# A graph network's edge loop: weights and thirds made tile by tile instead of for two tiles at once

**Profile.** How to read it: one execution, slowest core, us unless ns; L and a number is a source line. 1 busy time by engine, 2 the same in 40 slices (tenths; PEclk the granted TensorE clock), 3 DMA queues, 4 the chain that set the end, 5 groups by cost and what they waited for, 6 DMA issues and landing times. The chain is left out here.

```text
span 1414.5 us, 21581 instructions
## 1 busy us (share of the span) xinstructions
PE 1287.8 (91%) x6399; PEld 757.2 (54%) x6409; DVE 1057.7 (75%) x1927; ACT 745.6 (53%) x1942; POOL 784.9 (55%) x812
## 2 busy tenths in 40 slices
PE   5877899899997989999695999999999999985998
PEld 2434677444444569999662444444444444442443
DVE  8797788582117389999534999999999999974033
ACT  1333455100001269889553888888888888850100
POOL 0485999167750023610156888888888888810000
PEclk9999899999998899999897999999999999997999
DMA  8725990200000300060027454554545445301001
GB/s 243 67 82 141 58 29 2 53 11 16 16 13 0 120 6 7 11 88 1 13 83 221 141 158 151 153 156 144 162 143 157 152 152 156 107 1 68 0 21 39
DMA packets 102033, 118.22 MB, mean 84 GB/s; under 512 B 51865, under 2 KB 84313, under 8 KB 101921
## 3 DMA queue, kind: packets, MB, share of 16 engines
q1 hardware_dynamic: 83905, 45.24, 18.4%
q0 software_dynamic: 18016, 71.60, 16.5%
HBM read 96.23 MB, written 11.81 MB: 76 GB/s over the span
## 5 line engine op out<-in xcount | busy, mean ns | idle before, releaser
L690 POOL DMA_INDIRECT records<-recs,place_i x136 | 141.0, 1037 | 129.9 <-POOLq L938 54.7
L1538 POOL DMA_INDIRECT far<-far_rows,far_node x150 | 167.3, 1115 | 45.5 <-issue 25.3
L1684 ACT ACTIVATE far<-far,recs 128x128 f32<-128x128 f32 x450 | 138.6, 386 | 0.0
L1114 PE MATMUL sum_ps<-wx,early_weights 128*128 128x65 f32 x1024 | 123.4, 274 | 0.0
L1114 PEld LDWEIGHTS sum_ps<-wx,early_weights 128*128 128x128 f32 x1024 | 120.2, 193 | 0.7
L502 POOL TENSOR_SCALAR hot_i<-iota_row,il 128x128 f32<-128x128 bf16 x125 | 108.3, 883 | 13.6 <-DVE il L522 10.5
L812 PE MATMUL gcn_ps<-pair,hs 128*128 128x512 f32 x256 | 110.3, 592 | 3.2 <-DVE hs L887 3.2
L1583 PE MATMUL near_ps<-near_parts,hot_t 128*128 x450 | 89.8, 338 | 13.2 <-DVE hot_t L1711 13.2
L1673 ACT ACTIVATE pair<-f_ps,recs 128x256 f32<-128x256 f32 x150 | 72.2, 482 | 55.7 <-PE s_ps L1617 55.7
L277 POOL DMA_INDIRECT sorted_pairs<-pairs,spot x52 | 64.4, 1238 | 63.5 <-DVE spot L363 48.0
L579 PE MATMUL built_ps<-hot_i,hot_j 128*128 128x256 f32 x400 | 96.8, 385 | 1.7 <-ACT hot_i L513 1.6
(11 more groups left out here) (339 smaller groups left out, 3109.4 us busy)
## 6 DMA issues: line engine op xcount, KB each, us to landing
places<-local_rows SPq DMA_DIRECT2D x75, 64.0 KB, 3.8
pair<-zeros SPq DMA_DIRECT2D x1, 4352.0 KB, 19.1
s_all<-s_rows SPq DMA_DIRECT2D x8, 512.0 KB, 8.1
records<-empty_record SPq DMA_DIRECT2D x1, 2925.0 KB, 58.8
far<-far_rows,far_node POOLq DMA_INDIRECT x150, 4.6
recs<-in_edge_attr SPq DMA_DIRECT2D x1, 2176.0 KB, 25.8
records<-recs,place_i POOLq DMA_INDIRECT x136, 2.2
w_gcn<-in_L_gnn_W_gcn SPq DMA_DIRECT2D x2, 1024.0 KB, 9.0
```

The costliest lines, as they stand in the source:

```text
L690: c.nc.gpsimd.indirect_dma_start(c.rows[:, :], bass.IndirectOffsetOnAxis(ap=c.place_i[:, t:t + 1], axis=0), c.recs[:, t, :], None).then_in ...
L1114: last = nc.tensor.matmul(sum_ps[b % 2][:, h // 4, at:at + DH + 1], prob_t[:, n % PS, k, :], wx[:, k, h, :], start=(k == 0), stop=(k == NB ...
L1538: nc.gpsimd.indirect_dma_start(far[:, u % UNROLL, k, :], None, c.far[:, :], bass.IndirectOffsetOnAxis(ap=far_node[:, t:t + 1], axis=0)) \
L1684: last = nc.scalar.activation(far[:, r, k, m * MUL:(m + 1) * MUL], far[:, r, k, (4 + m) * MUL:(5 + m) * MUL], ACT.Copy, scale=c.recs[:, u ...
```

**Old kernel.**

| What | Value |
|---|---|
| median of 3 runs (lowest, highest) | 1415.71 us (1414.86, 1422.83) |
| profiled execution: its time, its span | 1416.37 us, 1414.5 us |
| PE busy | 1287.8 us, 91% |
| VectorE busy | 1057.7 us, 75% |
| ScalarE busy | 745.6 us, 53% |
| GpSimd busy | 784.9 us, 55% |
| `thirds` (into messages_1 and messages_2, x50) | 90.9 us, 1819 ns each |
| `weigh` (x75) | 90.6 us, 1208 ns each |

**Task.**

```python
w = ssp(edge_attr @ W_f1) @ W_f2 * (ssp(s0 @ W_s1) @ W_s2)
w1, w2, w3, w4 = jnp.split(w, 4, axis=-1)
x0e, x1e = split_irreps(x[edge_src])
sh0, sh1 = (edge_sh[:, 0], edge_sh[:, 1:4])
out0 = w1 * x0e * sh0[:, None] + w4 * (jnp.einsum('eum,em->eu', x1e, sh1) / jnp.sqrt(3.0))
out1 = w2[:, :, None] * x0e[:, :, None] * sh1[:, None, :] + w3[:, :, None] * x1e * sh0[:, None, None]
edge_feat = merge_irreps(out0, out1)
out = jax.ops.segment_sum(edge_feat, edge_dst, num_segments=old_x.shape[0])
```

**Patch.** VectorE's `weigh` becomes two instructions, one for each tile, each behind the two filter copies of its tile; each counts one up on the weights' semaphore, which now counts tiles. GpSimd's `thirds` becomes two instructions, each behind its tile's weights; the second signals the thirds. TensorE's `filters` and VectorE's `messages` wait for the tiles of a whole group, as before.

```diff
             def thirds(u):
 
                 b, r = u % 2, u % UNROLL
-                pool.wait_ge(weights_ready, u + 1)
                 freed(pool, sums_ready, u, RING)
-                nc.gpsimd.tensor_tensor(
-                    msg[u % RING][:, :, 1:4, :], far[:, r, :, 4 * MUL:].rearrange("p k (m v) -> p k m v", m=3),
-                    weight[:, b, :, 2:3, :].to_broadcast([P, TPS, 3, MUL]), ALU.mult).then_inc(thirds_ready, 1)
+                for k in range(TPS):
+                    pool.wait_ge(weights_ready, u * TPS + k + 1)
+                    last = nc.gpsimd.tensor_tensor(
+                        msg[u % RING][:, k, 1:4, :], far[:, r, k, 4 * MUL:].rearrange("p (m v) -> p m v", m=3),
+                        weight[:, b, k, 2:3, :].to_broadcast([P, 3, MUL]), ALU.mult)
+                last.then_inc(thirds_ready, 1)
...
             def filters(u):
                 pe.wait_ge(soft_shifted, u + 1)
-                freed(pe, weights_ready, u, 1)
+                freed(pe, weights_ready, u, 1, TPS)
...
             def weigh(u):
 
                 b = u % 2
-                dve.wait_ge(filter_out, (u + 1) * 2 * TPS)
                 dve.wait_ge(filtered, u + 1)
-                nc.vector.tensor_tensor(weight[:, b, :, :, :],
-                                        weight[:, b, :, :, :], s_ps[:].rearrange("p k (a v) -> p k a v", a=4),
-                                        ALU.mult).then_inc(weights_ready, 1)
+                for k in range(TPS):
+                    dve.wait_ge(filter_out, u * 2 * TPS + 2 * k + 2)
+                    nc.vector.tensor_tensor(weight[:, b, k, :, :], weight[:, b, k, :, :],
+                                            s_ps[:, k, :].rearrange("p (a v) -> p a v", a=4),
+                                            ALU.mult).then_inc(weights_ready, 1)
...
-                dve.wait_ge(weights_ready, u + 1)
+                dve.wait_ge(weights_ready, (u + 1) * TPS)
                 freed(dve, sums_ready, u, RING)
```

**After the run.** The kernel now needs 1.1% more time.

The changed kernel takes 1436.16 us (median of 4 runs, 1431.67 to 1443.01) beside 1417.31 us before (median of 4, 1414.86 to 1422.83): 18.85 us more, a ratio of 1.0111 with a 95% interval of 1.0078 to 1.0144.

A forecast was written before the change was run, and what follows sets the result against it. The prediction took GpSimd to set the pace of the steady loop, 6.52 us a turn. One more GpSimd instruction at about 0.15 us in 75 turns adds 11 us: 1415.7 + 11 = 1427 us, range 1412 to 1441 us.

The forecast's parts named there:

- a fixed price of 0.15 us a turn: GpSimd's split thirds: one more instruction per turn, partly overlapped, costs about 0.15 us, over 75 turns 11 us.
- The outcome called likeliest, within 1%: Whole kernel: time within 1% of before, chance 0.50, against 0.38 for slower and 0.12 for faster by over 1%.
- An earlier first tile gives nothing: Steady loop, GpSimd's thirds: GpSimd is still adding when the first tile's weights arrive, so having them earlier gains nothing.
- VectorE has slack: VectorE's weights: two instructions take 1.34 instead of 1.21 us, but VectorE appears to wait for GpSimd anyway.
- GpSimd sets the pace, with only short gaps at issue and no wait for another engine: Steady edge loop before the change: GpSimd alone sets the 6.52 us turn, pausing only briefly at issue.
- The way to the other side: VectorE's L1758 slips between the halves, GpSimd's gathers go undisturbed, each turn gains 0.2 us net; about 1405 us.

The follow-up runs named there:

- the delay: Against the changed kernel, VectorE first copies 256 elements of near_ps into a spare buffer ahead of every product; 1431.76 us beside 1419.26 us, ratio 1.0076.

**Why the time came out at 1436 us: right in direction and range, two terms missed.**

**Direction and range held, the range in part by luck.** The forecast was 1427 us, 1412 to 1441; 1436.16 us was measured, 18.85 us more than before where about 11 had been forecast. The forecast's sum had one term, a fixed price of 0.15 us a turn. It left out two of opposite sign, a hold-up of 0.46 us a turn and a gap of 0.27 us that vanished. Without the vanished gap the thirds' 0.60 us in each of 75 turns would have been 45 us, by this estimate about 1461 us and outside the range. The outcome called likeliest, within 1%, is not ruled out: the ratio is 1.0111, its interval 1.0078 to 1.0144.

**The main cause of the rise is the split of GpSimd's thirds, in two parts.** With the thirds alone in two instructions, the weights still made as one, the kernel took 1439.51 us beside 1419.26 (ratio 1.0113), as much as the whole change (1.0111); with the weights alone in two, 1419.55 beside 1419.26 (0.9996).

- *A fixed price of one more GpSimd instruction, about 0.14 us a turn.* It was forecast at 0.15. Cutting GpSimd's second addition in two instead, in the kernel before, raised the turn from 6.52 to 6.65 us and the time by a ratio of 1.0062.
- *A hold-up of the second half, 0.46 us a turn, which the forecast left out of its sum.* There the two engines keep each other out of the memory, as the traces read. VectorE's message multiplication (two inputs in SBUF, as the thirds have) comes up while the first half runs. When that half ends it goes ahead of the second half, which then takes 1.46 us instead of 1.00. When a copy of 0.41 us was added to VectorE's turn, so that the multiplication came up only in the second half, the two halves fell from 2.42 to 1.96 us and the turn from 6.85 to 6.65. The loop, from the first thirds to the last, took 482.0 us before, 503.1 in the changed kernel and 491.5 with this copy, each in one profiled execution. The whole time moved less clearly: its ratio to before was 1.0076 (1.0055 to 1.0097), and that interval overlaps the change's.

So the thirds cost 0.60 us more a turn. The turn grew by 0.33, because a gap of 0.27 us elsewhere in GpSimd's turn vanished: VectorE's turned one-hot, for which GpSimd's first addition waits, ended 4.88 us after the start of the thirds before and 4.87 after, while GpSimd came to that addition 0.6 us later.

The hold-up can go without the time coming back. With VectorE's turned one-hot issued ahead of its plain ones in the changed kernel, both halves ran undisturbed (1.95 us) and the kernel still took 1436.15 us, as turns of 7.05 and 6.52 us alternated. What stretched the longer ones was not isolated.

**"An earlier first tile gives nothing": right.** GpSimd ends its addition at 1058.04 + 0.73 = 1058.77 in the engines' merged timeline, after the weights' end at 1056.67 + 1.27 = 1057.94, and starts the first half at 1058.73. Signalling by tile, with the whole change, gave 1.0111; signalling by group, with the thirds alone split, 1.0113.

**"VectorE has slack": right for the weights.** They rose from 1.21 to 1.27 us (1.34 had been forecast) with no measurable change of the time, and even the copy of 0.41 us was absorbed. Both lie ahead of VectorE's message multiplication, which waits for the thirds anyway. VectorE's work behind that multiplication had no slack, as the next point shows.

**"GpSimd sets the pace, with only short gaps at issue and no wait for another engine": wrong for the kernel before.** The gap of 0.23 us ahead of its first addition, labelled issue, ended 0.14 or 0.15 us after the end of VectorE's turned one-hot, for which the program makes it wait, in the kernel before, with the weights alone split (one-hot's end 1055.62, addition 1055.76), with the addition split (1055.53, 1055.67) and with the delay (1062.07, 1062.21). VectorE in turn is held by the thirds. So a ring of both engines set 6.52 us: the thirds (1.82), 0.55 until VectorE's message multiplication ends, VectorE's work from there to the end of the turned one-hot (2.51), the wait of 0.15, GpSimd's two additions (1.49); these add up to 6.52. With 1.96 for the thirds and 0.14 for the wait the same sum gives 6.65, the turn measured with the delay. The changed kernel has no such gap, since there the one-hot ends 0.48 us early; GpSimd alone sets 6.85 us. The ring is read from these four traces and the program; issuing the turned one-hot first in the kernel before, as a test, did not settle it, since that made a new collision and ran at 1449.14 us. TensorE, busiest on the page before at 91%, sets neither turn: one more GpSimd instruction lengthened the turn before by that instruction's own 0.14 us, and a copy on VectorE shortened the changed one.

**The way to the other side had the right event and the wrong sign.** The forecast named VectorE's multiplication slipping between the halves, and expected GpSimd's gathers to gain 0.2 us by it. It did slip in. But from the thirds' end to the copy behind the gathers there were 2.71 us before and 2.70 after (the gathers 1.29 and 0.96, then 1.02 and 1.22), and the half behind it paid 0.46. Its price was also off by itself: 0.2 us in 75 turns are 15 us, which leads to about 1401 us and not to the 1405 named.

**How the memory is shared.** Wherever VectorE's message multiplication found a GpSimd multiplication running, in the turns read from each kernel, it ended 0.54 to 0.56 us after the end of the latter: after the whole thirds before (1059.15, 1059.70), after the first half in the changed kernel (1052.88, 1053.44), after the second with the delay (1059.01, 1059.56). VectorE's product and sums, with one input in PSUM, kept 0.94 to 0.95 and 0.67 to 0.68 us throughout.

The Trainium skill, "SBUF — State Buffer", section "Who interferes with whom", says that a VectorE instruction with two SBUF inputs contends with a GpSimd instruction that reads SBUF. The same page of the Trainium skill, section "SBUF: two separate sides", says that whichever of the two starts first gets the shared ports for its whole instruction and the other blocks. The traces agree, by the 0.54 to 0.56 us above.

**What to carry to other kernels.**

The long GpSimd instruction of this kernel also kept VectorE out of the memory; cut in two, it offered a place in the middle, and the waiting VectorE instruction took it, at 0.46 us a turn. Before cutting, look at which instruction of the other engine is already waiting at the cut, and whether the first piece could start any earlier at all. A gap marked "issue" ahead of an instruction with a semaphore wait should be laid beside the end of the instruction that it waits for: here a constant distance of 0.13 to 0.15 us in five kernels spoke for a wait. A missed term can hide behind another of opposite sign, so a time inside the range is no proof of the sum; the turn, stretch by stretch, is the better check.

**What had not been expected of the hardware.**

- At the cut the instruction that was already waiting got the memory, though GpSimd's next instruction had no other wait: first half, VectorE's message multiplication, second half, VectorE's addition behind it (1.22 us instead of 0.41), in turns.
- Adding a VectorE copy of 0.41 us to each turn of the changed kernel shortened the turn by 0.20 us.
- With the turned one-hot issued first in the kernel before, VectorE's plain one-hots, with one SBUF tensor as input, were stretched too beside a GpSimd addition: two took 1.03 us instead of 0.48 and ended at 1057.01, 0.09 us after the addition's end at 1056.92. The Trainium skill, "SBUF — State Buffer", section "Who interferes with whom", says that tensor_scalar can enter a mode that takes both ports and then contends with GpSimd. This run agrees so far; that the one-hots ran in that mode, no trace shows.
